# Dense embedding of a graph network: joint arithmetic on the halves' statistics in place of one aggregation per tile

### What does this kernel compute?

```python
def _layernorm(x, axis=-1, eps=1e-05):
    m = jnp.mean(x, axis=axis, keepdims=True)
    v = jnp.var(x, axis=axis, keepdims=True)
    return (x - m) / jnp.sqrt(v + eps)
...
    # layer 0, per node (gt_layer adds edge sums before its normalisation)
    z = x @ W_P_w + W_P_b
    embeds = z + W_pos
...
            mu = jnp.mean(out, axis=-1, keepdims=True)
            var = jnp.mean((out - mu) ** 2, axis=-1, keepdims=True)
            return (out - mu) / jnp.sqrt(var + 1e-06) * ln_s + ln_b
        embeds = gt_layer(edge_index, embeds, q1, k1, v1, ln1_s, ln1_b)
        embeds = gt_layer(edge_index, embeds, q2, k2, v2, ln2_s, ln2_b)
        return embeds @ inv_w + inv_b
...
    h = jnp.maximum(_layernorm(x, axis=-1), 0.0)
    x = x + _L0_gnn_ref(h, edge_index, ...)
    h = jnp.maximum(_layernorm(x, axis=-1), 0.0)
    x = x + _L1_gnn_ref(h, edge_index, L1_gnn_W_gcn, L1_gnn_b_gcn, L1_gnn_W_V)
```

### What does the change do?

The aggregations go. At the step's end seven operations, each over the four kinds and three tiles together (twelve values per partition), work on the halves' means and sums of squared deviations: sum of the two means, their difference, sum of the two deviations; then nmean as minus half the sum of means, the deviations over the number of features, a quarter of the squared difference, and the sum of these two, the variance. nmean is now a tensor_tensor with a tile of -0.5, and the first wait for the statistics of all four kinds stands at the step's end. The constants and the statistics' tile are set once by GpSimd.

```diff
--- before.py
+++ after.py
@@ -666,7 +666,12 @@
 
         SX, SX2, SE0, SE1 = range(4)
         st = sb("st", [P, 4, G, 6])
-        mv = sb("mv", [P, 4, 4, G, 2])
+        var = sb("var", [P, 4, 4, G])
+        half = sb("half", [P, 4, G])
+        per = sb("per", [P, 4, G])
+        both = sb("both_means", [P, 4, G])
+        apart = sb("means_apart", [P, 4, G])
+        within = sb("within", [P, 4, G])
         nmean = sb("nmean", [P, 4, 4, G])
         std = sb("std", [P, 4, 4, G])
         rstd = sb("rstd", [P, 4, 4, G])
@@ -695,7 +700,9 @@
         dve_passed = sem("embed_dve_passed")
         cleared = sem("cleared")
         stat = [sem(f"stat{i}") for i in range(4)]
-        mv_ready = sem("mv_ready")
+        halves_read = sem("halves_read")
+        parts_ready = sem("parts_ready")
+        var_ready = sem("var_ready")
         nmean_ready = sem("nmean_ready")
         std_ready = sem("std_ready")
         rstd_ready = sem("rstd_ready")
@@ -805,7 +812,10 @@
             pool.memset(e0[:, :, :, D:], 0.0)
             pool.memset(e1[:, :, :, D:], 0.0)
             pool.memset(x2[:, :, :, W:], 0.0)
-            pool.memset(mv[:, :, :, :, :], 1.0).then_inc(cleared, 1)
+            pool.memset(half[:, :, :], -0.5)
+            pool.memset(per[:, SX:SX2 + 1, :], 1.0 / W)
+            pool.memset(per[:, SE0:SE1 + 1, :], 1.0 / D)
+            pool.memset(st[:, :, :, :], 1.0).then_inc(cleared, 1)
             pool.wait_ge(cleared, 1)
             pool.wait_ge(aux_loaded, 64)
 
@@ -857,12 +867,22 @@
                     o = dve.bn_stats(st[0:p, place, j, :], tile[:, j, :])
                 o.then_inc(stat[place], 1)
 
-            def mean_var(place, m, p, n, g):
-                need(dve, stat[place], g + 1)
-                dve.sem_inc(dve_passed, 1)
-                for j in range(n):
-                    o = dve.bn_aggr(mv[0:p, m % 4, place, j, :], st[0:p, place, j, :])
-                return o
+            def moments(par, s):
+
+                each = [st[:, :, :, i] for i in (1, 2, 4, 5)]
+                need(dve, var_ready, s)
+                dve.tensor_tensor(both[:, :, :], each[0], each[2], ALU.add)
+                dve.tensor_tensor(apart[:, :, :], each[0], each[2], ALU.subtract)
+                dve.tensor_tensor(within[:, :, :], each[1], each[3], ALU.add).then_inc(halves_read, 1)
+                need(dve, halves_read, s + 1)
+                need(dve, row_ready, s - 8)
+                dve.tensor_tensor(nmean[:, par, :, :], both[:, :, :], half[:, :, :], ALU.mult).then_inc(nmean_ready, 1)
+                dve.tensor_tensor(within[:, :, :], within[:, :, :], per[:, :, :], ALU.mult)
+                dve.scalar_tensor_tensor(out=apart[:, :, :], in0=apart[:, :, :], scalar=0.25, in1=apart[:, :, :],
+                                         op0=ALU.mult, op1=ALU.mult).then_inc(parts_ready, 1)
+                need(dve, parts_ready, s + 1)
+                need(dve, rstd_ready, s - 3)
+                dve.tensor_tensor(var[:, par, :, :], within[:, :, :], apart[:, :, :], ALU.add).then_inc(var_ready, 1)
 
             def step(s, m):
                 par, before = m % 4, (m - 1) % 4
@@ -891,9 +911,6 @@
                     p, n = shape(g)
                     need(dve, e1_ready, g + 1)
                     stats(e1[0:p, mg % 4, 0:n, 0:D], SE1, p, n)
-                if exists(s):
-                    p, n = shape(s)
-                    last = mean_var(SX, m, p, n, s)
                 if exists(gh):
                     need(dve, nmax_ready, gh + 1)
                     dve.reciprocal(inv[0:ph, hs, 0:nh], nrm[0:ph, hs, 1, 0:nh]).then_inc(inv_ready, 1)
@@ -914,11 +931,6 @@
                     need(dve, row_ready, gh - 1)
                     dve.tensor_tensor(k[0:ph, hs, 0:nh], inv[0:ph, hs, 0:nh], rstd[0:ph, (m - 2) % 4, SX2, 0:nh],
                                       ALU.mult).then_inc(k_ready, 1)
-                g, mg = s - M, m - M
-                if exists(g):
-                    p, n = shape(g)
-                    last = mean_var(SE1, m, p, n, g)
-
                 g, mg = s - X, m - X
                 if exists(g):
                     p, n = shape(g)
@@ -962,16 +974,12 @@
                     p, n = shape(g)
                     need(dve, e0_ready, g + 1)
                     stats(e0[0:p, mg % 4, 0:n, 0:D], SE0, p, n)
-                for g, place in ((s - X, SX2), (s - Z, SE0)):
-                    if exists(g):
-                        p, n = shape(g)
-                        last = mean_var(place, m, p, n, g)
                 if measured(s):
-                    last.then_inc(mv_ready, 1)
-                    need(dve, mv_ready, s + 1)
-
-                    need(dve, row_ready, s - 8)
-                    dve.tensor_scalar(nmean[:, par, :, :], mv[:, par, :, :, 0], -1.0, None, ALU.mult).then_inc(nmean_ready, 1)
+                    for place, g in ((SX, s), (SE1, s - M), (SX2, s - X), (SE0, s - Z)):
+                        if exists(g):
+                            need(dve, stat[place], g + 1)
+                            dve.sem_inc(dve_passed, 1)
+                    moments(par, s)
 
             dve.wait_ge(cleared, 1)
             dve.wait_ge(aux_loaded, 64)
@@ -992,9 +1000,9 @@
                         o = nc.scalar.mul(rw[0:p, mg % 2, j, :], r[0:p, mg % 4, j, :], w[0:p, mg % 2, j:j + 1])
                     o.then_inc(rw_ready, 1)
                 if measured(s - 1):
-                    need(act, mv_ready, s)
-                    nc.scalar.activation(std[:, before, 0:2, :], mv[:, before, 0:2, :, 1], ACT.Sqrt, bias=c["eps"][:, 0:1])
-                    nc.scalar.activation(std[:, before, 2:4, :], mv[:, before, 2:4, :, 1], ACT.Sqrt,
+                    need(act, var_ready, s)
+                    nc.scalar.activation(std[:, before, 0:2, :], var[:, before, 0:2, :], ACT.Sqrt, bias=c["eps"][:, 0:1])
+                    nc.scalar.activation(std[:, before, 2:4, :], var[:, before, 2:4, :], ACT.Sqrt,
                                          bias=c["eps"][:, 1:2]).then_inc(std_ready, 1)
                 g, mg = s - H, m - H
                 if exists(g):
```

### Where does the old version spend its time?

The page is one execution under the profiler, slowest core; times in us unless marked ns, Lnnn a source line. Parts: engine busy times, 40 slices in busy tenths (PEclk is TensorE's granted clock), DMA queues, the critical chain, the costliest instruction groups (busy, mean ns, idle before and its releaser), DMA issues. The chain is left out here.

```text
span 5070.1 us, 81958 instructions
## 1 busy us (share of the span) xinstructions
PE 3950.2 (78%) x17865; PEld 3048.2 (60%) x17865; DVE 3723.9 (73%) x13592; ACT 2798.4 (55%) x7488; POOL 2683.5 (53%) x3830
## 2 busy tenths in 40 slices
PE   7886477777777677777748888788789997998897
PEld 2464366666666555555526666666667774766665
DVE  7996599999999565555537776776679995766665
ACT  0253477777777444333325554555479994545444
POOL 0177455555555577777755555665310006777776
PEclk9998799999999766555557776886799997988988
DMA  1132677777777433333323222332146663333332
GB/s 29 34 96 71 146 239 232 234 233 227 232 230 237 129 113 112 112 112 112 112 82 93 85 85 78 88 86 80 46 164 217 216 214 119 91 97 100 101 103 76
DMA packets 486495, 666.73 MB, mean 132 GB/s; under 512 B 89971, under 2 KB 348437, under 8 KB 486266
## 3 DMA queue, kind: packets, MB, share of 16 engines
q1 hardware_dynamic: 392186, 435.25, 28.0%
q0 software_dynamic: 94080, 229.20, 15.6%
HBM read 330.39 MB, written 355.85 MB: 135 GB/s over the span
## 5 line engine op out<-in xcount | busy, mean ns | idle before, releaser
L1291 POOL DMA_INDIRECT dst_rows<-embed,gather_idx x392 | 394.3, 1006 | 187.0 <-issue 106.8
L1291 POOL DMA_INDIRECT src_rows<-embed,gather_idx x392 | 384.6, 981 | 119.4 <-issue 119.4
L1096 PE MATMUL ps_x<-w2c,e1T 128*128 128x256 f32 (+1 forms) x782 | 219.9, 421 | 252.9 <-DVE x L930 252.5
L1498 ACT COPY carry<-ps_a 32x136 f32<-32x136 f32 x392 | 103.5, 264 | 548.5 <-PE ps_a L1589 541.4
L1059 PE MATMUL ps_hth<-r,rw 128*128 128x256 f32 x1564 | 372.4, 389 | 0.6 <-ACT rw L992 0.6
L1306 POOL DMA_INDIRECT x_rows<-x_new,final_idx x196 | 196.2, 1001 | 325.2 <-DVE x_new L1459 277.2
L1797 PE MATMUL n_ps_z<-n_wsum,n_hT 128*128 128x256 f32 x1564 | 359.2, 379 | 0.3 <-DVE n_hT L1718 0.3
L1587 PE MATMUL ps_a<-vals,same_src 128*128 128x136 f32 x784 | 251.5, 417 | 129.7 <-DVE avg L1367 68.5
L1059 PEld LDWEIGHTS ps_hth<-r,rw 128*128 128x128 f32 x1564 | 308.9, 198 | 47.5 <-ACT rw L992 1.4
L1096 PEld LDWEIGHTS ps_x<-w2c,e1T 128*128 128x128 f32 (+1 forms) x782 | 149.3, 205 | 296.0 <-issue 274.5
L1628 PE MATMUL ps_kv<-qkv,cT 128*128 128x256 f32 x784 | 268.5, 504 | 71.7 <-DVE x_new L1472 63.5
(11 more groups left out here) (254 smaller groups left out, 12598.5 us busy)
## 6 DMA issues: line engine op xcount, KB each, us to landing
embed<-xt SPq DMA_DIRECT2D x260, 396.0 KB, 4.3
embed<-e SPq DMA_DIRECT2D x260, 198.0 KB, 4.5
x_rows<-x SPq DMA_DIRECT2D x130, 396.0 KB, 4.5
n_x_in<-x_rows SPq DMA_DIRECT2D x130, 396.0 KB, 3.3
xt<-in_x_dram SPq DMA_DIRECT2D x130, 384.0 KB, 3.7
out_dram<-n_o_sb SPq DMA_DIRECT2D x130, 384.0 KB, 2.3
keys<-sorted_key_rows SPq DMA_DIRECT2D x98, 256.0 KB, 3.4
krow<-key_rows SPq DMA_DIRECT2D x49, 256.0 KB, 3.2
```

The source lines that it names most:

```text
L1096: o = pe.matmul(ps_x[0:p, j, :], e1T[:, mg % 2, j, 0:p], c["w2c"][:, :], start=True, stop=True)
L1291: pool.indirect_dma_start(tile[:, slot, j, :], None, source[:, :], bass.IndirectOffsetOnAxis(idx[:, islot, kind, j:j + 1], 0)).then_inc(lo ...
L1498: nc.scalar.copy(carry[QUAD:, j, :], ps_a[QUAD:, j, 0:VW]).then_inc(carry_ready, 1)
```

### How long did it take before?

| | us |
|---|---|
| median of 3 runs | 5105.01 |
| lowest, highest | 5088.5, 5113.45 |
| profiled execution, its time | 5071.82 |
| its span | 5070.1 |
| dense embedding in that span, first to last nmean | 559.0 to 1694.1 |

### What was predicted before the run?

VectorE was taken to set the pace in the dense embedding. Per step 0.75 us added less 0.25 us given back makes 0.5 us, times 131 about 65 us more: 5170 us, between 5120 and 5215 us.

### Faster or slower?

| | before | after |
|---|---|---|
| median, us | 5096.76 | 5184.06 |
| lowest, highest, us | 5076.88, 5113.45 | 5175.65, 5194.95 |
| dense embedding in the profiled execution, first to last nmean, us | 1135.1 | 1224.7 |
| usual distance between two nmean, us | 8.29 | 8.90 |

A forecast was written before the change was run, and what follows sets the result against it.

The forecast's parts named there:

- VectorE sets the pace, GpSimd waits for k: Steady dense embedding: VectorE bounds it; GpSimd idles 243.2 of 600 us waiting for k, once per step of 8.7 us.
- The first joint operation is held by GpSimd's addition, as nmean was: Step's end: the first of seven new operations, reading two SBUF operands, waits until GpSimd's bias2 addition ends; nmean took 0.88 us.
- The aggregations removed between k and nmean only turn into waiting: Between k and nmean: removing nine aggregations saves nothing, since the addition's end stays as far behind k.
- The operations behind the held one add 0.75 us: Behind the held operation: the six remaining new operations, two of them dependent, lengthen each step by about 0.75 us.
- The aggregations removed ahead of k give back 0.25 us: Ahead of k on the path: three removed aggregations shorten each step by 0.25 us.
- The sum, 0.5 us per step and 65 us: Whole dense embedding: 0.75 us added less 0.25 us given back, 0.5 us per step, times 131 about 65 us more.
- The strongest way to the other side: Joint operations not held: each step loses 1.9 and gains 0.85 us, 137 us less, about 4970 us; chance of faster 0.11.

The follow-up runs named there:

- e1: Not a run: data in the kernel whose statistics are aggregated between k and nmean; the kernel before without eight of those nine aggregations took ratio 1.0013.

### Why was the prediction right, and which of its terms were off?

The change makes the kernel slower because it takes work from a stretch of the step in which VectorE has to wait anyway, and adds work behind that wait. A step's k, the VectorE result that GpSimd waits for, starts a chain of work on GpSimd that ends with a 1.81 us addition over 768 elements. One small VectorE operation meets this addition and does not finish until it is over: nmean before the change, the first of the seven joint operations after it. In the step read before and the one read after, that operation ends 5.46 us behind k. Behind it the change adds 0.79 us per step, and ahead of k it takes away 0.19 us: the step grows from 8.29 to 8.90 us, and the dense embedding from 1135.1 to 1224.7 us. The kernel goes from 5096.8 to 5184.1 us.

Point by point:

- **VectorE sets the pace, GpSimd waits for k.** Right. After the change GpSimd still waits for k in every step (266.4 of 600 us), and in the same 600 us no wait of VectorE for another engine's result is seen; over the whole dense embedding such waits come to 6.2 us (3.6 for ScalarE, 2.6 for TensorE). But GpSimd is not without effect: the end of its addition, itself timed by k, sets when VectorE gets on.
- **The first joint operation is held by GpSimd's addition, as nmean was.** Right. It has a median of 1248 ns for twelve elements, and ends at 1325.30 when the addition ends at 1325.26. With the addition cut to three elements its median is 180 ns, and nmean's in the kernel before with the same cut is 174 instead of 890 ns. The Trainium skill, "SBUF — State Buffer", section "Who interferes with whom", says that a VectorE instruction with two SBUF inputs contends with a GpSimd instruction that reads SBUF; its section "Summary: rules for kernel authors" says that the second of such a pair to issue blocks until the first finishes. By that rule, the trace agrees: 1248 ns against 180. The section "Who interferes with whom" also says that a VectorE instruction with at most one SBUF input outside the two-port modes does not contend; the aggregations, which read one operand, had at most 183 ns in 1564 instances of before. nmean read one tile as well and was held all the same, so the number of tiles read does not decide alone.
- **The aggregations removed between k and nmean only turn into waiting.** Right, and shown by itself: the kernel before with eight of these nine aggregations left out in each step (the statistics of e1 and x2 and two tiles of e0 are then not worked out) took 1.0013 times as long (0.9973 to 1.0053), with a step of 8.29 us as before; nmean just grew from 890 to 1018 ns.
- **The operations behind the held one add 0.75 us.** Right in kind, slightly small: 0.79 us. They take 0.70 us from the held operation's end to the next statistics, but nmean had let the next statistics start 0.09 us before its own end, and that overlap is gone. With six such operations put behind nmean in the kernel before, and nothing removed, the step grew by 0.76 to 0.81 us and the time by 126 us (ratio 1.0263, 1.0174 to 1.0352): added work behind the held operation is enough for a loss.
- **The aggregations removed ahead of k give back 0.25 us.** Too large: 0.19 us. The 0.25 us go by the length of a group of aggregations (0.54 us for six), which includes the last one's tail; from start to start three of them take 0.22 us.
- **The sum, 0.5 us per step and 65 us.** The two terms together were 0.1 us per step short; 0.6 us times 131 is 79 us. Another 8 us or so come at the ends of the loop of eight steps, which the sum left out: there two nmean were about 11.7 us apart before and are about 12.9 us apart now. VectorE's idle time there was 41.3 us in all before and is 49.9 us now. That makes the 87 us measured. The forecast of 5170 us came nearer than its sum: it started from 5105 us for the kernel before, whose median in the comparison is 5096.8, and this luck hides 8 of the 22 us that the sum was short.
- **The strongest way to the other side: if the joint operations are not held, each step loses 1.9 us of aggregations and nmean and gains 0.85 us, 4970 us.** It did not come about, and its price was too large. With the addition cut short the first joint operation is free (GpSimd's chain of work is shorter then too): the changed kernel's step is 0.49 us below that of the kernel before, 7.80 against 8.29 us, and not 1.05 us; the time is 5062.5 against 5091.8 us. From start to start the twelve aggregations cost 1.0 us and not 1.1, and two costs were left out. w, held by another GpSimd operation, soaks up the three aggregations removed ahead of it (0.37 us until the next start against 0.12). And the first joint operation starts 0.80 us behind the start of the last statistics, where the aggregations of x2 could start after 0.58. Nor is the joint form cheaper by itself: the kernel before with the same cut took 5021.8 us, 41 us less than the changed one. All that it could have gained was nmean's waiting.

ScalarE gets its variances later now: it waited 152.4 of 600 us for them. That this is not the cause is shown twice. VectorE, which sets the pace, waited only 3.6 us for ScalarE's results in the whole dense embedding, as before; and in the kernel before with six more operations behind nmean, ScalarE was not delayed and the time was longer still. TensorE's granted clock in the dense embedding was 0.90 after and 0.95 before; VectorE waited for TensorE 2.6 us in all after and 4.9 us before, so that did not set the time either.

What stays open: why the end of the unrolled loop costs more when the step has more behind the held operation. VectorE is idle there for 3.2 us on average before and 3.8 us after, put down to no releaser.

### What carries over to other kernels?

Before counting what a removal saves, look for the operation behind it that is far longer than its size warrants, and see what ends with it: if another engine's operation sets its end, and that operation is timed by something earlier on the same path, removals ahead of it are worth nothing and additions behind it count in full (0.76 to 0.81 us per step for six operations that take 0.75 us). A twelve-element operation of 0.88 us was the sign here. And measure a small operation's cost from start to start, with the held time taken off: a saving that consists of held time moves to the next operation that is held in the same way.

### What did the runs show of the hardware?

- A tensor_tensor of twelve elements per partition takes 0.17 to 0.18 us alone, is followed by an independent one after 0.09 us and by one that depends on it after 0.20 us. An aggregation of six numbers takes 0.15 us and is followed by the next after about 0.07 us, so twelve single aggregations (1.0 us from start to start) cost hardly more than seven joint operations with two waits (0.86 us).
- Two SBUF operands of three elements (w) are enough to be held by a 1.00 us GpSimd multiply: its median went from 197 to 395 ns when the three aggregations ahead of it were gone. In the steps read it started 2.30 us behind k before and 2.10 us after, and ended 2.50 and 2.49 us behind k, as the multiply ended (2.48 and 2.47).
- A twelve-element tensor_scalar (nmean, one tile read) was held by a GpSimd addition as well, 890 ns against 174 without it; aggregations that ran inside the same addition took 183 ns at most.
